# Slopes of layers two and three kept in PSUM, 1/σ applied after the projection, W1 turned on the chip, and a new order

## The diff under test

- Layer norm: the centred x is turned and passed through relu without 1/σ. 1/σ multiplies the results of the projection as they leave PSUM (`xl_outA/B`, `parts_a`, `ends_d`, `wh_out`), so the power on GpSimd is no longer ahead of the transposes.
- W1 turned comes from eight transposes on TensorE and two copies, not from a DMA of 512 KB. W1 is loaded in two halves, and the first transposed adjacency goes ahead of the second x.
- Layers 2 and 3: a spread source column is turned by two transposes into a row (`r_c`, `r_d`), which ScalarE's Prelu reads, adding the target term as its bias. It writes the slopes of each half into PSUM, into two banks for a batch, from which VectorE's masked step reads. `termsT_c`, `terms_c`, `t_c` and the six products of `r_d` go, and `source_hi/lo` with them.
- Layer 1's scores lie in one bank for each head, not two heads' halves in one.
- The last step: x is added to the relu part first, and `min(u, 1) +` that sum is the output.
- Warm-up products: 13 + 5 before, 13 + 4 + 4 + 4 + 4 now. All orders and banks are new.

```diff
-        warmA@0 xnT_a0.0@0 xnT_a1.0@1 b1@2 wa1@3 xnT_a0.1@4 xnT_a1.1@5 xlHB0.0@6 xlLB0.0 xlHB1.0@7 xlLB1.0
-        xlHA0.0@0 termsT_a.0@1 xlHA1.0@3 xlLA0.0 xlLA1.0 t_b.0@2,6,1,7 xlHB0.1@4 xlHB1.1@0 xlLB0.1 warmB@3 wa2@3
+        warmA@0 xnT_a0.0@0 warmD@1 xnT_a1.0@1 w1T@2,3 b1@4 warmE@5 xlHA0.0@5 wa1@6 xlHA1.0@7 xlLA0.0
+        xnT_a0.1@2 xlHB0.0@3 xlLB0.0 xnT_a1.1@4 xlHB1.0@0 xlLB1.0 xlLA1.0 xlHA0.1@6 xlHB0.1@1 xlLA0.1
+        termsT_a.0@5 xnT_a0.2@3 xlLB0.1 xlHB1.1@2 xlLB1.1 t_b.0@4,7,5,6 warmB@3 xlHB0.2@3 xlLB0.2 wa2@0
...
-WARM = {"warmA": 13, "warmB": 5}
+WARM = {"warmA": 13, "warmB": 4, "warmC": 4, "warmD": 4, "warmE": 4}
...
-            "xnT_d": (hT_lo_d_done, "half"), "whH": (wh_done, "half"), "r_d": (l_d_done, "both"),
+            "xnT_d": (hT_lo_d_done, "half"), "whH": (wh_done, "half"), "r_d": (e_d_done, "last half first"),
...
+                elif counts == "last half first":
+                    pe.wait_ge(read, half(ub, 1 - place))
...
-                nc.gpsimd.tensor_scalar(dst[b % 2][:, n, :], src[:, n, :], less[b % 2][:, n:n + 1],
-                                        scale[b % 2][:, n:n + 1], ALU.add, ALU.mult).then_inc(done, 1)
+                nc.gpsimd.tensor_scalar(dst[b % 2][:, n, :], src[:, n, :], less[b % 2][:, n:n + 1], 1.0, ALU.add, ALU.mult).then_inc(done, 1)
...
+            def l_c_step(b, n):
+
+                act.wait_ge(r_c_mm, whole(b))
+                nc.scalar.activation(banks_of("r_c", None, b)[1 - n][:, (1 - n) * N:(2 - n) * N], banks_of("r_c", None, b)[0][:, 0:N], ACT.Prelu, bias=ends_c[b % 2][:, n, 1:2],
+                                     scale=1.0, alpha=1 / SLOPE).then_inc(l_c_done, 1)
...
-                nc.vector.scalar_tensor_tensor(xl[b % 2][:, n, 0:GW], banks_of("xlHA", n, b)[0][:, 0:GW], 1.0, b1_row[:, 0:GW],
-                                               ALU.add, ALU.add).then_inc(xlA_done, 1)
+                nc.vector.scalar_tensor_tensor(xl[b % 2][:, n, 0:GW], banks_of("xlHA", n, b)[0][:, 0:GW], rstd_a[b % 2][:, n:n + 1], b1_row[:, 0:GW],
+                                               ALU.mult, ALU.add).then_inc(xlA_done, 1)
...
+            def ends_c_step(b, n):
+
+                dve.wait_ge(xl_c_mm, half(b, n))
+                wait(dve, l_c_done, half(b, n, 2))
+                if b == 0:
+                    dve.wait_ge(b2_done, 2)
+                nc.vector.scalar_tensor_tensor(ends_c[b % 2][:, n, :], banks_of("xl_cH", n, b)[0][:, D2:D2 + 2], -SLOPE, ends_c_less[:],
+                                               ALU.mult, ALU.add).then_inc(ends_c_done, 1)
...
+            def w1_turned():
+
+                dst = take_banks(pe, "w1T", None, None)
+                pe.wait_ge(ident_done, 1)
+                pe.wait_ge(in_w1[0], 16)
+                pe.wait_ge(in_w1[1], 16)
+                for h in range(H):
+                    for k in range(KC):
+                        at = h % 2 * D + k * P
+                        last = nc.tensor.transpose(dst[h // 2][:, at:at + P], w1_sb[:, k, h * F:(h + 1) * F], ident[:])
...
+            def source_row(b, name, ends, ready, done):
+
+                dst = take_banks(pe, name, None, b)[0]
+                pe.wait_ge(ready, half(b, 1))
+                for n in range(NC):
+                    last = nc.tensor.transpose(dst[:, n * P:(n + 1) * P], ends[b % 2][:, n, 0:1].to_broadcast([P, P]), ident[:])
+                last.then_inc(done, 1)
...
             def r_d_step(b):
-
-                dst, = take_banks(pe, "r_d", None, b)
-                pe.wait_ge(hT_lo_d_done, half(b, 1))
...
-                products = [(w, h, k) for h, w in ((hT_hi_d, source_hi), (hT_hi_d, source_lo), (hT_lo_d, source_hi)) for k in range(KC)]
-                for at, (w, h, k) in enumerate(products):
-                    last = nc.tensor.matmul(dst[:, 0:N], w[:, k, :], h[b % 2][:, :, k, :], start=(at == 0), stop=(at == len(products) - 1))
-                last.then_inc(r_d_mm, 1)
+                source_row(b, "r_d", ends_d, ends_d_done, r_d_mm)
```

More of the change, by code:

```diff
@@ L41 @@
[L41 to L50, removed]
@@ L289, in gat_stack @@
         mask_d_done, r_d_mm = sem("mask_d_done"), sem("r_d_mm")
-        source_hi_done, source_lo_done = sem("source_hi_done"), sem("source_lo_done")
-        target_d_done, l_d_done, e_d_done, p_d_done = sem("target_d_done"), sem("l_d_done"), sem("e_d_done"), sem("p_d_done")
+        ends_d_done, l_d_done, e_d_done, p_d_done = sem("ends_d_done"), sem("l_d_done"), sem("e_d_done"), sem("p_d_done")
         top8_done, rest_done, top16_done, inv_d_done, kept_done = sem("top8_done"), sem("rest_done"), sem("top16_done"), sem("inv_d_done"), sem("kept_done")
         pT_d_mm, pT_d_done, o_d_mm = sem("pT_d_mm"), sem("pT_d_done"), sem("o_d_mm")
-        u_d_done, r_d_done, elu_done, out_done = sem("u_d_done"), sem("r_d_done"), sem("elu_done"), sem("out_done")
+        u_d_done, r_d_done, ry_done, out_done = sem("u_d_done"), sem("r_d_done"), sem("ry_done"), sem("out_done")
         READ = {
-            "wa1": (wa1_lo_done, "once"), "b1": (b1_done, "once"), "wa2": (wa2_lo_done, "once"), "w2_sums": (w2_sums_done, "once"), "wa3": (source_lo_done, "once"),
-            "xnT_a": (hT_lo_a_done, "half"), "xlHA": (xlA_done, "half"), "xlHB": (xlB_done, "half"), "termsT_a": (terms_a_done, "whole"), "t_b": (e_b_done[1], "two each"),
+            "w1T": (w1T_done, "one each"), "wa1": (wa1_lo_done, "once"), "b1": (b1_done, "once"), "wa2": (wa2_lo_done, "once"), "w2_sums": (w2_sums_done, "once"), "wa3": (wa3_lo_done, "once"),
+            "xnT_a": (hT_lo_a_done, "half"), "xlHA": (xlA_done, "half"), "xlHB": (xlB_done, "half"), "termsT_a": (terms_a_done, "whole"), "t_b": (e_b_done, "pairs"),
             "pT_bA": (pT_b_done[0], "half"), "pT_bB": (pT_b_done[1], "half"), "o_bA": (h1_done, "half"),
-            "xl_cH": (xl_c_done, "half"), "termsT_c": (terms_c_done, "whole"), "t_c": (e_c_done, "both"), "pT_c": (pT_c_done, "half"), "o_c": (y_done, "half"),
-            "xnT_d": (hT_lo_d_done, "half"), "whH": (wh_done, "half"), "r_d": (l_d_done, "both"),
-            "pT_d": (pT_d_done, "half"), "o_d": (r_d_done, "half"),
+            "xl_cH": (xl_c_done, "half"), "r_c": (e_c_done, "last half first"), "pT_c": (pT_c_done, "half"), "o_c": (y_done, "half"),
+            "xnT_d": (hT_lo_d_done, "half"), "whH": (wh_done, "half"), "r_d": (e_d_done, "last half first"),
+            "pT_d": (pT_d_done, "half"), "o_d": (u_d_done, "half"),
         }
@@ L318, in take_banks @@
                     pe.wait_ge(read, 1)
+                elif counts == "one each":
+                    pe.wait_ge(read[place], 1)
                 elif counts == "whole":
@@ L398, in w3_low, with inverse_spread, centre @@
                 nc.gpsimd.tensor_tensor(w3_lo[:, :, 0:D3], w3_sb, w3_hi[:, :, 0:D3].bitcast(F32), ALU.subtract).then_inc(w3_lo_done, 1)
-            def inverse_spread(b, veps, rstd, veps_done, xn_done, done):
+            def inverse_spread(b, veps, rstd, veps_done, used, done):
                 pool.wait_ge(veps_done, whole(b))
-                wait(pool, xn_done, half(b, 1, 2))
+                for sem_used in used:
+                    wait(pool, sem_used, half(b, 1, 2))
                 nc.gpsimd.tensor_tensor(rstd[b % 2][:], veps[b % 2][:], minus_half[:], ALU.pow).then_inc(done, 1)
             def rstd_a_step(b):
-                inverse_spread(b, veps_a, rstd_a, veps_a_done, xn_a_done, rstd_a_done)
+                inverse_spread(b, veps_a, rstd_a, veps_a_done, (xlA_done, xlB_done), rstd_a_done)
             def rstd_d_step(b):
-                inverse_spread(b, veps_d, rstd_d, veps_d_done, xn_d_done, rstd_d_done)
-            def normalise(b, n, dst, src, less, scale, scale_done, turned, done):
-                pool.wait_ge(scale_done, whole(b))
+                inverse_spread(b, veps_d, rstd_d, veps_d_done, (wh_done,), rstd_d_done)
+            def centre(b, n, dst, src, less, less_ready, turned, done):
+                pool.wait_ge(*less_ready)
                 wait(pool, turned, half(b, n, 2))
-                nc.gpsimd.tensor_scalar(dst[b % 2][:, n, :], src[:, n, :], less[b % 2][:, n:n + 1],
-                                        scale[b % 2][:, n:n + 1], ALU.add, ALU.mult).then_inc(done, 1)
+                nc.gpsimd.tensor_scalar(dst[b % 2][:, n, :], src[:, n, :], less[b % 2][:, n:n + 1], 1.0, ALU.add, ALU.mult).then_inc(done, 1)
             def low(dst, full, hi, done):
@@ L540, in slope, with l_b_of @@
                 return nc.scalar.activation(t, t, ACT.Prelu, bias=0.0, scale=SLOPE, alpha=1 / SLOPE)
[L542 to L552 removed]
+            def l_b_of(b, i):
+                act.wait_ge(t_b_mm[i], whole(b))
+                for h in PAIRS[i]:
+                    last = slope(banks_of("t_b", None, b)[h])
+                last.then_inc(l_b_done[i], 1)
+            def l_c_step(b, n):
+                act.wait_ge(r_c_mm, whole(b))
```

(122 more changed lines are left out.)

278 lines of the change are left out of this document (122 added, 156 removed).

## What the kernel has to compute

```python
NEG = {1: -1e9, 2: -1e9, 3: -9e15}
def gat(h, mask, W, a_src, a_dst, heads):        # layers 1 (4 heads) and 2 (1 head)
    xl = (h @ W).reshape(B, N, heads, F)
    e = leaky_relu(src(xl)[:, :, None] + dst(xl)[:, None], 0.2)   # src, dst: dot with a_src, a_dst
    attn = softmax(where(mask, e, NEG), axis=1)
    return einsum('bsdh,bshf->bdhf', attn, xl) + bias
h = relu(layernorm(x))                            # x: 32 x 256 x 256
x = x + gat(elu(gat(h, mask, W1, ..., heads=4)), mask, W2, ..., heads=1)
h = relu(layernorm(x))
Wh = h @ W                                        # layer 3
e = where(adj > 0, leaky_relu(Wh @ a1 + (Wh @ a2)^T, 0.2), NEG[3])
p = softmax(e, axis=2); p = where(p < 16th largest of its row, 0, p)
x = x + elu(p @ Wh)
```

## Where the time went without the edit

| | before |
|---|---|
| time, median of 3 | 115.05 us |
| profiled execution's own time | 113.88 us, the lowest of the three |
| its span, slowest core (4) | 113.8 us; the eight cores 109.8 to 113.8 |
| busy: PE, DVE, ACT, POOL | 101.2, 83.5, 81.4, 56.5 us |
| ScalarE's first read of W1 (on landing) | starts at 7.63 us |
| TensorE's share of the chain that ended last | 78% |
| chain's last TensorE piece before the first ScalarE or VectorE piece behind the dense part | ends at 92.97 us |

### Its profile

The page is one execution under the profiler, slowest core; times in us unless marked ns, Lnnn a source line. Parts: engine busy times, 40 slices in busy tenths (PEclk is TensorE's granted clock), DMA queues, the critical chain, the costliest instruction groups (busy, mean ns, idle before and its releaser), DMA issues.

```text
span 113.8 us, 2575 instructions; the slowest of 8 cores (109.8 to 113.8 us)
## 1 busy us (share of the span) xinstructions
PE 101.2 (89%) x724; PEld 89.8 (79%) x724; DVE 83.5 (73%) x355; ACT 81.4 (72%) x231; POOL 56.5 (50%) x91
## 2 busy tenths in 40 slices
PE   5982599999999999999999999999999997796750
PEld 2320599879989999989889999999998996764430
DVE  6409026798737995489879887596878989999942
ACT  4032020499889998999998899977699448879870
POOL 6061500469830396999797667413406874002340
PEclk9998555899999999999999999999999999999998
DMA  2999998960000000000000000000000110000132
GB/s 51 177 259 298 261 272 204 334 218 10 0 0 0 9 0 0 3 3 6 0 0 0 0 6 0 0 6 0 6 0 0 46 46 0 0 9 0 49 138 92
DMA packets 6864, 7.12 MB, mean 63 GB/s; under 512 B 577, under 2 KB 6337, under 8 KB 6850
## 3 DMA queue, kind: packets, MB, share of 16 engines
q1 hardware_dynamic: 6850, 6.96, 22.4%
HBM read 5.91 MB, written 1.05 MB: 61 GB/s over the span
## 4 chain that ended last, share of the span: by engine, by line
PE 78%; issue 6%; ACT 5%; DVE 3%; DMA 3%; POOL 2%; ACTq 0%; DVEq 0%; POOLq 0%
PE bank L990 18%; PE bank L1079 13%; PE bank L966 12%; PE bank L1013 11%; PE bank L996 9%; PE bank L933 3%; PE bank L1060 3%; DMA x_in<-in_x 3%; PE bank L920 2%; PE bank L983 2%; PE bank L1131 2%; ACT p_d L528 2%; ACT r_d L622 2%; POOL xn_a L416 1%; PE bank L914 1%
## 5 line engine op out<-in xcount | busy, mean ns | idle before, releaser
L432 POOL TENSOR_SCALAR s_b<-s_b,inv_b 128x256 f32<-128x256 f32 x32 | 15.3, 496 | 12.1 <-DVE inv_b L799 12.1
L528 ACT ACTIVATE s_b<-s_b,min_b 128x256 f32<-128x256 f32 x32 | 16.0, 513 | 0.3 <-DVE min_b L716 0.3
L1079 PE MATMUL bank<-pT_b,xl 128*128 128x128 f32 x128 | 15.8, 275 | 0.0
L1079 PEld LDWEIGHTS bank<-pT_b,xl 128*128 128x128 f32 x128 | 15.0, 192 | 0.0
L420 POOL TENSOR_TENSOR h1T_lo<-h1T,h1T_hi 128x512 fp32r<-128x512 f32 x8 | 10.2, 1286 | 6.2 <-DVE h1T L810 6.1
L716 DVE CUSTOM_DVE_ANT_0 s_b<-bank,maskT 128x256 f32<-128x256 f32 x32 | 11.8, 420 | 0.7 <-ACT bank L540 0.6
L540 ACT ACTIVATE bank<-bank 128x512 f32<-128x512 f32 x20 | 10.7, 590 | 1.5 <-PE bank L1060 1.2
L404 POOL TENSOR_TENSOR rstd_a<-veps_a,minus_half 128x2 f32<-128x2 f32 x4 | 2.8, 699 | 15.5 <-DVE veps_a L740 15.5
L456 POOL TENSOR_TENSOR u_d<-u_d,y 128x256 f32<-128x256 f32 x6 | 4.6, 775 | 11.6 <-DVE u_d L889 11.6
L990 PE MATMUL bank<-w_hi,hT_hi_a 128*128 128x264 f32 (+1 forms) x32 | 10.2, 336 | 0.0
L503 ACT ACTIVATE pT_b<-bank 128x512 f32<-128x512 f32 x16 | 9.1, 598 | 0.7 <-PE bank L966 0.7
(11 more groups left out here) (145 smaller groups left out, 299.2 us busy)
## 6 DMA issues: line engine op xcount, KB each, us to landing
x_in<-in_x SPq DMA_DIRECT2D x4, 256.0 KB, 8.3
adjT<-in_adj_turned SPq DMA_DIRECT2D x4, 256.0 KB, 8.8
adj_d<-in_adj SPq DMA_DIRECT2D x4, 256.0 KB, 8.4
out_x<-u_d SPq DMA_DIRECT2D x8, 128.0 KB, 1.7
s_b<-in_w SPq DMA_DIRECT2D x1, 512.0 KB, 6.3
s_b<-in_w_turned SPq DMA_DIRECT2D x1, 512.0 KB, 9.5
u_b<-in_w_turned SPq DMA_DIRECT2D x1, 512.0 KB, 9.8
h1T<-in_w SPq DMA_DIRECT2D x1, 512.0 KB, 10.8
```

Source lines behind the costliest of these rows:

```text
L432: last = nc.gpsimd.tensor_scalar(s[:, n, h, :], s[:, n, h, :], inv_b[b % 2][:, n, h:h + 1], 1.0, ALU.mult, ALU.mult)
L528: last = nc.scalar.activation(dst[:, i, :], src[:, i, :], ACT.Exp, bias=bias[:, i:i + 1], scale=-1.0, accum_out=sums[:, i:i + 1])
L1079: last = nc.tensor.matmul(to, xl[b % 2][:, k, h * F:(h + 1) * F], pT_b[b % 2][:, n, h, k, :], start=(k == 0), stop=(k == KC - 1))
```

## On the chip

Run time went down by 7.9%.

The changed kernel takes 105.22 us (median of 4 runs, 105.19 to 105.68), against 114.53 us (median of 4, 113.88 to 115.1) before: ratio 0.921, 95% interval 0.916 to 0.926, 9.3 us faster. The forecast was 106.0 us, 102.5 to 110.

What follows compares the result with a forecast made beforehand. The prediction took TensorE to bound the kernel. From 115 us it took 6.9 (head), 2.4 (clock), 3.2 (middle) and 1 (tail), added 3.5 (dense part), giving 105, plus 1 of new waits: 106.0 us, range 102.5 to 110.

Steps and rivals of the forecast that it cites:

- TensorE is the bound: Whole kernel: TensorE carries 78% of the chain that ended last and is full from 16 to 93 us.
- The rival: Middle: ScalarE and two banks per row stop TensorE about 2 us in eight rows; 117 us; slower by over 1%: 0.04.
- The head: Start of the kernel: first projection at about 10 us instead of 16.85 with W1 turned on the chip, 6.9 us gained.
- The clock: Early products, at a granted clock of 0.50: with the hole gone and warm-ups in it, about 2.4 us come back.
- The middle: Layers two and three: TensorE products go and pairs of transposes come, 0.8 us less per batch, 3.2 us for four.
- 3.5 us of score products and warm-ups: Dense part: sixteen score products (about 1.7 us) and two warm-ups of four (0.9 us each) come in, 3.5 us lost.
- The tail: End of kernel: last addition beside the exponential, top-16 work earlier, source row waits for the finished projection; 1 us gained.
- 1 us of new waits: Added to the sum of 105 because ScalarE's load falls by less than TensorE's: 1 us lost.

## Looking back

### Why the prediction was right in its sum, and where its steps were not

The main cause is that TensorE, which bounds this kernel, starts its real work about 5 us earlier and at full clock, and then needs 4.5 us less from there to the end. With the old head put back whole (turned W1 loaded, score products first, two groups of warm-up products of zeros out) and all else of the change kept, the kernel took 109.98 us against 105.22: 4.8 of the 9.3 us. (By the ratios to the kernel before it is 5.3, with a wide interval, 0.936 to 0.998 for the old head; by the median core's span 3.8.) The first projection of layer 1 marks the split, in us over the eight cores of one profiled execution:

| kernel | first projection starts: median (range) | from there to the core's end: median (range) |
|---|---|---|
| before | 15.04 (12.91 to 16.85) | 97.0 (96.7 to 97.6) |
| before, with W1 turned on the chip | 14.20 (13.99 to 16.13) | 96.7 (96.3 to 97.1) |
| changed, with the old head | 13.79 (12.67 to 16.29) | 92.7 (92.3 to 93.0) |
| changed | 10.20 (10.10 to 10.93) | 92.5 (92.1 to 92.7) |

In the kernel before the start differs by 3.9 us between cores and the rest by 0.9, so a late start passes whole into the span. With the old head the start is late again and the rest hardly changes (in the changed kernel 1.7 us of score products lie in the rest, which stand ahead of the start in the other three rows). The 4.5 us behind the start are the new code and order together; an estimate of 2.4 to 2.8 us of them is TensorE work that the slopes in PSUM save (3.2 us by the chain, at the 0.76 to 0.88 us of time for each us of work that 3.8 us of added zero products showed, 108.56 us). What is left, some 2 us, is a remainder and was not isolated: the shorter tail, layer 1's scores in one bank for each head, the changed last step and the new order all lie in it.

- **TensorE is the bound.** Right. It stays 20.00 of 20 us busy in the middle, and products of zeros added ahead of each row of source terms cost 0.76 to 0.88 of their own length. The rival, that ScalarE (19.27 of 20 us before) and the two PSUM banks that each row of source terms keeps stop TensorE, was priced at 117 us. (Its own numbers, eight rows at 2 us on top of the sum's 105, give 121.) It did not come: ScalarE is 18.65 of 20 us busy after, and the products of zeros ahead of the rows found no slack to vanish in.
- **The head: first projection at 10 us, 6.9 us gained.** Nearly right in size on the slowest core, 10.93 us and 5.9 us; by the medians of the cores it is 10.20 us and 4.8 us, since the cores of the kernel before waited unequally for turned W1: 3.47 us on the slowest, 0.57 on the fastest. The step that failed is its cause, "with W1 turned on the chip". The turn alone in the kernel before gave 114.7 us, no gain, and moved the first projection by 0.8 us. What frees the first projection is that it takes the columns that need no score products and stands ahead of them: with turned W1 loaded in the new order it started at 9.79 us on the slowest core, and with the score products ahead of it again (and two warm-up groups out) at 16.29. The parts seem to stand in for one another: the warm-ups taken out alone cost nothing that was resolved, the turn undone alone 1.9 to 3.1 us, and these two with the score order 4.8. The score order was not undone alone.
- **The clock: 2.4 us back.** Nearly right: on the slowest core the kernel before ran its projections at a granted clock of 0.50 from 16.85 to 20.9 us, and half of these 4 us is 2.0. The granted clock in 10 to 20 us went from 0.53 (near the lower level, 1.2 GHz) to 1.00 (2.4 GHz), and the sixteen score products from 3.54 to 1.84 us. That the warm-ups bring it was only partly borne out. Without two groups the clock fell for about 3 us after TensorE had stood still for 1.1 us and done transposes and small products, but the time did not rise measurably (ratio 0.9215 against 0.921). The Trainium skill, "Perfetto Trace Analysis", Matmul Optimizations, says that the matmul engine scales its power with its use and that products should therefore run back to back; the trace agrees, with clock 1.00 in the new head and 0.51 in 10 to 20 us with the old one and its hole of 4.68 us.
- **The middle: 0.8 us less work for each batch.** Right: the turned parts (0.29 us), the products of terms (0.24) and the six products of the source row (0.71) went, and the turned rows came with 0.22 us each, two of them 0.31.
- **3.5 us of score products and warm-ups added to the dense part.** Mis-sized by 1 us. The score products came to 1.68 us, but two of the warm-up groups stand ahead of the first projection. Between it and the tail there are two groups of four (1.04 and 0.88 us in the chain) where one of five stood (1.09), so the warm-ups added 0.8 us and not 1.8. The dense part (from the first projection to the tail) did not shorten all the same. It was to lose 2.1 us (2.4 and 3.2 back, 3.5 added) and lasted 76.4 us against 76.1.
- **The tail: 1 us gained.** This term was mis-sized. The tail went from 20.8 to 15.9 us, 4.9 us, because the new order pulls work forward: TensorE's share of it fell from 13.3 to 9.8 us and VectorE's from 16.4 to 13.0, since one batch's top-16 steps and one batch's last projection now lie in the dense part. That is also why the dense part kept its length: with its own terms as measured it would have lost about 3 us, and 3.5 us of TensorE's tail work came into it. The errors cancel in the sum, by luck: 3.9 us too little for the tail against 2.4 too much for the dense part and 1.0 for the head.
- **1 us of new waits on top.** This term had no measured source, and the traces show none: in the changed kernel TensorE stood still for 0.14 us of the 76.4. Without it the sum is 105 us, nearer to the 105.22 measured.
- **Code and order counted apart.** The prediction added the parts as if each held by itself, which failed. With the new code in the old order, bent only where it had to be, the kernel took 121.0 us, slower than before, as TensorE waited 3.7 us for the columns of the new row and the clock fell to 0.91 in 60 to 80 us. With the new order but 1/σ ahead of the transposes again it took 118.9 us, 8.2 us of it waits for the second norm. So neither the new code in the old order nor the new order without the late 1/σ is even as fast as the kernel before. The old code with all of its steps in an order as new as this was not tried.

### What to carry to other kernels

In a hand-ordered kernel that one engine bounds, count the time from that engine: when its first real work starts, at which clock, and how much work stands in the order; then price a saved microsecond by padding one in. Read the head on every core and not on the slowest alone: here the wait for one load was 0.6 us on one core and 3.5 on another. Don't credit a late load's replacement with the wait it removes before asking whether the work behind it needed the load at all: here the gain lay in putting independent work first. A change that shifts waits is only as good as the order laid around it, so measure the two together, and undo the parts of a head together as well as alone.

### What the runs showed of the hardware

- The slopes' Prelu takes 446 to 458 ns (128x256) where it writes to PSUM, and took 489 ns into SBUF. The Trainium skill, "ScalarE: Activation LUTs", Step-by-step: what each stage is for, says that PSUM is the port of lower latency for ScalarE's output; the trace agrees, with 31 to 43 ns for each.
- TensorE's clock fell to half at about 9 us on the slowest core with the turn alone in the kernel before, though the engine had idled only 0.81 us since the warm-ups, with transposes and one-row products in between. On three of the other seven cores the score products, from 10.4 to 10.6 us on, still ran in 1.92 us, on the other four in 2.74 to 3.55. With eight more warm-up products among the same kinds of work the clock stayed at 1.00 from 5 to 25 us on all eight cores.
- Eight turned blocks of W1 took 1.04 us at a granted clock of 1.00 and 1.97 us where it had fallen to half.
- In the kernel with 1/σ ahead, TensorE's three holes of 2.71, 2.87 and 2.60 us were followed by a granted clock of 0.60 (72 to 76 us), 0.73 (90.2 to 96) and 0.73 (99.6 to 106), so a wait there costs more than its own length.
